# Column numbers of a one-hot read from PSUM, x split in small pieces, first loads reordered, loops written out

### Which function is being tuned?

```
ea   = edge_attr @ W_edge.T + b_edge              # 100000 x 96
msg  = relu(x[src] + ea)                          # gather of node rows
aggr = segment_sum(msg, dst, num_segments=6250)   # dst is sorted
h    = relu(((1 + eps) * x + aggr) @ W1.T + b1)
out  = layernorm(x + h @ W2.T + b2)
```

### Which lines change?

`col_f` is no tile in SBUF any more but a slice of the PSUM tile `node_ps`, which also holds the two results of the MLP; TensorE therefore waits for the one-hot of a step before it writes there. x is loaded in four parts, ahead of `dst_rows` and the weights, by ScalarE's queue, once the first indices have landed; the loads of `edge_attr` from the third chunk on wait for x. VectorE splits x in groups of 4 tiles instead of 12, as the parts arrive and before the check of `dst`; TensorE turns x as it arrives too. The first matmul of the MLP (`hidden`) moves behind the projection of a step, on ScalarE its ReLU moves behind those of the messages. The steps on TensorE, VectorE and ScalarE, and all gathers on GpSimd, are written out without hardware loops; SyncE keeps its loop.

```diff
     BLOCKS = XT + 1
-    SPLIT = 12
-    assert XT % SPLIT == 0
+    SPLIT = 4
+    PARTS = 4
+    PART = XT // PARTS
+    assert XT % SPLIT == 0 and PART % SPLIT == 0 and PART % HALF == 0
...
+            step(t, t % SLOTS, t // SLOTS + 1)
+
+    def once(eng, step, last):
+
+        for t in range(last):
             step(t, t % SLOTS, t // SLOTS + 1)
...
-        col_f = sb("col_f", [P, W])
...
+        col_f = node_ps[:, 2 * P:2 * P + W]
...
+        ROWS = FULL - FULL % 16
...
-            for s in range(SLOTS):
-                load(s * CHUNK, s, P, K)
-                if 0 < s < TURNS:
+            def load_src(s):
+
+                sp.dma_start(src_idx[s][:], src[s * CHUNK:(s + 1) * CHUNK].rearrange("(p k) -> p k", k=K)
+                             ).then_inc(src_loaded[s], 16)
...
+            def load_rest(s):
+
+                sp.dma_start(dst_idx[s][:], dst[s * CHUNK:(s + 1) * CHUNK].rearrange("(p k) -> p k", k=K)
+                             ).then_inc(dst_loaded[s], 16)
+                sp.dma_start(attr[s][:], edge_attr[s * CHUNK:(s + 1) * CHUNK, :].rearrange("(p k) f -> p k f", k=K)
+                             ).then_inc(attr_loaded[s], 16)
+
+            load_src(0)
+            sp.wait_ge(src_loaded[0], 16)
+            load_rest(0)
+            for s in range(1, SLOTS):
+                load_src(s)
+                if s < TURNS:
                     load_side(s * GROUP * CHUNK, s)
+            load_rest(1)
+            for j in range(PARTS):
+                sp.wait_ge(x_loaded[j], 16)
+            for s in range(2, SLOTS):
+                load_rest(s)
             with sp.Fori(1, ROUNDS) as i:
...
 
-            for s in range(SLOTS):
-                pool.wait_ge(src_loaded[s], 16)
-                gather(s, P, pooled(s))
-            with pool.Fori(1, ROUNDS) as i:
-                for s in range(SLOTS):
-
-                    pool.wait_ge(added, i * (2 * SLOTS) + (2 * (s - SLOTS) + 2))
-
-                    pool.wait_ge(src_loaded[s], i * 16 + 16)
-                    pool.sem_inc(pool_steps, 1)
-                    gather(s, P, K - 1 if sided(s) else K)
-            for t in range(ROUNDS * SLOTS, CHUNKS):
+            for t in range(CHUNKS):
                 s = t % SLOTS
-                pool.wait_ge(added, 2 * (t - SLOTS) + 2)
+                if t >= SLOTS:
+                    pool.wait_ge(added, 2 * (t - SLOTS) + 2)
...
-            act.dma_start(dst_rows[0:FULL, :], dst[0:FULL * CHUNK].rearrange("(t e) -> t e", e=CHUNK)
+            act.wait_ge(src_loaded[0], 16)
+            act.dma_start(eps_col[:], eps.rearrange("(a b) -> a b", a=1).to_broadcast([F, 1])
+                          ).then_inc(eps_loaded, 16)
+            x_by_row = x[0:P * XT, :].rearrange("(p j) f -> p j f", j=XT)
+            for j in range(PARTS):
+                act.dma_start(x_rows[:, j * PART:j * PART + PART, :], x_by_row[:, j * PART:j * PART + PART, :]
+                              ).then_inc(x_loaded[j], 16)
+            act.dma_start(x_rest[0:XREST, :], x[P * XT:N, :]).then_inc(x_rest_loaded, 16)
+            act.dma_start(dst_rows[0:ROWS, :], dst[0:ROWS * CHUNK].rearrange("(t e) -> t e", e=CHUNK)
+                          ).then_inc(rows_loaded, 16)
+            act.dma_start(dst_rows[ROWS:FULL, :], dst[ROWS * CHUNK:FULL * CHUNK].rearrange("(t e) -> t e", e=CHUNK)
...
-            act.dma_start(eps_col[:], eps.rearrange("(a b) -> a b", a=1).to_broadcast([F, 1])
-                          ).then_inc(bias_loaded, 16)
-            act.dma_start(x_rows[:], x[0:P * XT, :].rearrange("(p j) f -> p j f", j=XT)).then_inc(x_loaded, 16)
-            act.dma_start(x_rest[0:XREST, :], x[P * XT:N, :]).then_inc(x_loaded, 16)
...
             def one_window(t, s, uses):
                 if within(t, 3, CHUNKS + 3):
                     root(t - 3, (s - 3) % 2)
-                if within(t, 2, CHUNKS + 2):
-                    hidden(t - 2)
                 if within(t, 0, CHUNKS):
                     copy_half(t, 0)
                     copy_half(t, 1)
                 if within(t, 1, CHUNKS + 1):
                     relu_half(t - 1, (s - 1) % SLOTS, 0)
                     relu_half(t - 1, (s - 1) % SLOTS, 1)
+                if within(t, 2, CHUNKS + 2):
+                    hidden(t - 2)
+                if within(t, 1, CHUNKS + 1):
...
 
-            dve.wait_ge(rows_loaded, 32)
+            dve.wait_ge(eps_loaded, 16)
+            nc.vector.tensor_scalar(eps1_col[:], eps_col[:], 1.0, None, ALU.add).then_inc(eps_ready, 1)
+            for g in range(XT // SPLIT + 1):
+                if g < XT // SPLIT:
+                    at, n, of = P, SPLIT, x_rows[:, g * SPLIT:g * SPLIT + SPLIT, :]
+                    dve.wait_ge(x_loaded[g * SPLIT // PART], 16)
+                else:
+                    at, n, of = XREST, 1, x_rest[0:XREST, :].unsqueeze(1)
+                    dve.wait_ge(x_rest_loaded, 16)
+                to = pieces[0:at, g * SPLIT:g * SPLIT + n, :, :]
+                rest = [left[j][0:at, 0:n, :] for j in range(2)]
+                nc.vector.tensor_copy(to[:, :, 0, :], of).then_inc(parted, 1)
+                dve.wait_ge(parted, 5 * g + 1)
+                nc.vector.tensor_tensor(rest[0], of, to[:, :, 0, :], ALU.subtract).then_inc(parted, 1)
+                dve.wait_ge(parted, 5 * g + 2)
+                nc.vector.tensor_copy(to[:, :, 1, :], rest[0]).then_inc(parted, 1)
+                dve.wait_ge(parted, 5 * g + 3)
+                nc.vector.tensor_tensor(rest[1], rest[0], to[:, :, 1, :], ALU.subtract).then_inc(parted, 1)
+                dve.wait_ge(parted, 5 * g + 4)
+                nc.vector.tensor_copy(to[:, :, 2, :], rest[1]).then_inc(parted, 1)
...
             nc.vector.tensor_scalar(uncovered_i[:], widest[:], float(W), None, ALU.is_gt).then_inc(check_ready, 1)
 
-            dve.wait_ge(bias_loaded, 64)
-            nc.vector.tensor_scalar(eps1_col[:], eps_col[:], 1.0, None, ALU.add).then_inc(eps_ready, 1)
-            dve.wait_ge(x_loaded, 32)
-            for g in range(XT // SPLIT + 1):
-                at, n, of = (P, SPLIT, x_rows[:, g * SPLIT:g * SPLIT + SPLIT, :]) if g < XT // SPLIT else (
-                    XREST, 1, x_rest[0:XREST, :].unsqueeze(1))
...
         def _(pe):
 
             pe.wait_ge(ident_made, 1)
+            for g in range(XGROUPS + 1):
+                if g >= 2:
+                    pe.wait_ge(sums_begun, g - 1)
+                if g < XGROUPS:
+                    pe.wait_ge(x_loaded[g * HALF // PART], 16)
+                    for j in range(HALF):
+                        last = nc.tensor.transpose(tp[g % 2][0:F, j * P:j * P + P], x_rows[:, g * HALF + j, :],
+                                                   ident[:])
+                else:
+                    pe.wait_ge(x_rest_loaded, 16)
+                    last = nc.tensor.transpose(tp[g % 2][0:F, 0:XREST], x_rest[0:XREST, :],
+                                               ident[0:XREST, 0:XREST])
+                last.then_inc(x_turned, 1)
...
-            pe.wait_ge(bias_loaded, 64)
+            pe.wait_ge(bias_loaded, 48)
...
-            def messages(t, s, uses):
+            def hidden(v, node):
+
+                if since(v, 1):
+                    pe.wait_ge(res_ready, v + 0)
+                nc.tensor.matmul(hid[0:F, 0:W], w1_t[:], sums_t[:, bass.ds(node, W)],
+                                 start=True, stop=True).then_inc(hid_done, 1)
+            def messages(t, s, uses, node=None):
...
                     gather_side(group, s, first_block(r) - AFTER_ADD[r - 1], first_block(r))
                 if within(t, 0, CHUNKS):
                     project(t)
+                if node is not None:
+                    pe.wait_ge(window_added, t - 1)
+                    if within(t, 2, CHUNKS + 1):
+                        pe.wait_ge(onehot_made, t + 0)
+                    hidden(t - 2, node)
...
                 nc.tensor.matmul(mlp[0:W, 0:F], hid_t[:], w2_t[:], start=True, stop=True).then_inc(mlp_done, 1)
 
             def one_window(t, s, uses):
+                node = None
                 if within(t, 2, CHUNKS + 2):
                     node = pe.value_load(chunk_base_i[0:1, bass.ds(t - 2, 1)], min_val=0, max_val=TAIL)
-                    pe.wait_ge(window_added, t - 1)
-                    hidden(t - 2, node)
-                messages(t, s, uses)
+                messages(t, s, uses, node)
...
-                steps(pe, one_window, CHUNKS + 3)
+                once(pe, one_window, CHUNKS + 3)
```

More of the change, by code:

```diff
@@ L216, in build_gnn @@
         sp_steps = sem("sp_steps")
-        pool_steps = sem("pool_steps")
         act_steps = sem("act_steps")
@@ L223, in build_gnn @@
         bias_loaded = sem("bias_loaded")
-        x_loaded = sem("x_loaded")
+        x_loaded = [sem(f"x_loaded{j}") for j in range(PARTS)]
+        x_rest_loaded = sem("x_rest_loaded")
+        eps_loaded = sem("eps_loaded")
         iotas_made = sem("iotas_made")
@@ L459, in _ @@
             with act.If(spread == 0):
```

(8 more changed lines are left out.)

### Where does the old version spend its time?

How to read it: one execution, slowest core, us unless ns; L and a number is a source line. 1 busy time by engine, 2 the same in 40 slices (tenths; PEclk the granted TensorE clock), 3 DMA queues, 4 the chain that set the end, 5 groups by cost and what they waited for, 6 DMA issues and landing times.

```text
span 986.2 us, 23601 instructions
## 1 busy us (share of the span) xinstructions
PE 796.4 (81%) x6658; PEld 704.3 (71%) x6659; DVE 574.9 (58%) x2229; ACT 251.8 (26%) x604; POOL 737.3 (75%) x745
## 2 busy tenths in 40 slices
PE   0359889978979879879879879879979888898774
PEld 0248778867868768768768768768868777788674
DVE  0575666656646656646756656656656656666523
ACT  0333222212212222212212212222221221222221
POOL 5777777777777777777777777777777777777772
PEclk9979999979979989979979989998998998999975
DMA  6423434433333334434333333334433333334221
GB/s 200 112 50 83 99 95 96 98 77 81 94 78 94 96 77 97 97 77 97 92 82 89 87 84 90 94 80 95 95 79 95 88 86 90 83 95 95 48 49 22
DMA packets 100933, 86.73 MB, mean 88 GB/s; under 512 B 76322, under 2 KB 76322, under 8 KB 100724
## 3 DMA queue, kind: packets, MB, share of 16 engines
q0 software_dynamic: 23552, 36.19, 16.4%
q1 hardware_dynamic: 54432, 39.60, 15.8%
q10 hardware_dynamic: 22868, 10.15, 4.0%
HBM read 82.24 MB, written 3.61 MB: 87 GB/s over the span
## 4 chain that ended last, share of the span: by engine, by line
PE 47%; POOL 24%; issue 14%; DVE 9%; DMA 3%; ACTq 1%; DVEq 1%; POOLq 0%; ACT 0%
POOL x_src L328 24%; PE side_ps L792 20%; PE ep L773 11%; PE win L814 9%; PE tp L761 4%; DMA x_rest<-in_x 2%; PE node_ps L822 2%; DVE res L619 2%; DVE hot L578 1%; DVE onehot L593 1%; DVE sums_t L600 1%; DVE left L527 1%; DVE left L531 1%; DVEq L646 1%; DVE stats L623 0%
## 5 line engine op out<-in xcount | busy, mean ns | idle before, releaser
L328 POOL DMA_INDIRECT x_src<-in_x,src_idx x736 | 736.5, 1001 | 229.9 <-issue 221.6
L792 PE MATMUL side_ps<-pieces,hot 128*128 128x288 bf16 (+1 forms) x2254 | 313.9, 293 | 11.0 <-DVE hot L578 11.0
L792 PEld LDWEIGHTS side_ps<-pieces,hot 128*128 128x128 bf16 (+1 forms) x2254 | 224.0, 101 | 69.3 <-DVE hot L578 15.2
L773 PE MATMUL ep<-w_edge_t,attr_t 97*128 97x96 f32 x1564 | 210.0, 292 | 1.1 <-ACT attr_t L385 1.0
L773 PEld LDWEIGHTS ep<-w_edge_t,attr_t 97*128 97x128 f32 x1564 | 203.4, 209 | 7.1 <-ACT attr_t L385 5.2
L407 ACT ACTIVATE std<-mean_var,ln_eps 96x1 f32<-96x1 f32 x98 | 28.9, 295 | 662.9 <-DVE mean_var L626 662.9
L578 DVE TENSOR_SCALAR hot<-side_off 128x256 bf16<-128x256 int16 x1104 | 179.8, 252 | 2.8
L814 PE MATMUL win<-onehot,msg 128*96 128x96 f32 x1564 | 155.7, 255 | 1.9 <-DVE onehot L593 1.9
L814 PEld LDWEIGHTS win<-onehot,msg 128*96 128x96 f32 x1564 | 151.7, 172 | 4.8 <-ACT msg L394 2.1
L600 DVE TENSOR_TENSOR sums_t<-sums_t,win 96x96 f32 x98 | 24.6, 251 | 185.5 <-PE win L814 185.5
L543 DVE TENSOR_TENSOR msg<-ep,x_src 128x384 f32<-128x384 f32 x196 | 103.7, 549 | 47.3 <-DMA x_src<-in_x,src_idx 24.6
(11 more groups left out here) (68 smaller groups left out, 284.3 us busy)
## 6 DMA issues: line engine op xcount, KB each, us to landing
attr<-in_edge_attr SPq DMA_DIRECT2D x97, 384.0 KB, 3.1
x_src<-in_x,src_idx POOLq DMA_INDIRECT x736
x_win<-in_x ACTq DMA_DIRECT2D x98, 36.0 KB
out<-y ACTq DMA_DIRECT2D x98, 36.0 KB
x_rows<-in_x ACTq DMA_DIRECT2D x1, 2304.0 KB
src_idx<-in_src SPq DMA_DIRECT2D x97, 4.0 KB, 1.7
dst_idx<-in_dst SPq DMA_DIRECT2D x97, 4.0 KB
dst_rows<-in_dst ACTq DMA_DIRECT2D x1, 388.0 KB
```

The costliest lines, as they stand in the source:

```text
L328: nc.gpsimd.indirect_dma_start(out=x_src[0:pc, s, k, :], out_offset=None, in_=x, in_offset=bass.IndirectOffsetOnAxis(ap=src_idx[s][0:pc, k ...
L773: last = nc.tensor.matmul(ep[h][0:pc, j * F:j * F + F], attr_t[h][:, j * P:j * P + pc], w_edge_t[:], start=True, stop=True)
L792: last = nc.tensor.matmul(side_ps[:, c, 0:PIECES * F], hot[hot_slot(s, b)][0:at, c, :], pieces[0:at, b, :, :], start=(b == 0), stop=(b == XT))
```

### How fast was the old version?

| | |
|---|---|
| time, median of 3 | 990.91 us (989.07 to 991.48) |
| profiled execution: its own time; span in the profile | 988.05 us; 986.2 us |
| TensorE: matmul busy; weight loads busy | 796.4 us (81%); 704.3 us (71%) |
| VectorE busy | 574.9 us (58%) |
| ScalarE busy | 251.8 us (26%) |
| GpSimd busy | 737.3 us (75%) |
| chain that ended last, by engine | PE 47%, POOL 24%, issue 14%, DVE 9%, DMA 3% |

### Faster or slower?

Faster: a run takes 4.0% less time than it did.

The changed kernel takes 950.2 us (median of 4, 949.76 to 950.41) where the kernel before took 990.0 us beside it: ratio 0.9596, 95% interval 0.9579 to 0.9613, 40 us less. The profiled execution took 950.23 us, its span is 948.4 us.

What follows compares the result with a forecast made beforehand. GpSimd's gathers were taken to bound the kernel: 6.4 + 735 x 1.245 + 0.94 + 3 = 925 us, plus an 18.4 us tail makes 944 us of span, plus 4.7 us makes 949 us; range 939 to 968.

Steps and rivals of the forecast that it cites:

- The main cause: GpSimd's gathers: VectorE's node one-hot, both operands in SBUF, stretches them; col_f in PSUM ends that, most of 46 us.
- The step that one engine decides: Whole kernel: GpSimd never stops and alone sets the time; earlier starts and steps of other engines shorten nothing by themselves.
- The second half: TensorE: hidden behind the projection removes most of its 65.8 us of waiting for res, so it keeps up with faster gathers.
- The first half: TensorE, VectorE, ScalarE: earlier x, finer splits and written-out loops let them step sooner but shorten nothing by themselves.
- The first gather: Start of GpSimd's gathers: put at 6.4 us, as in the kernel before.
- Remaining stretch: Gathers during VectorE's splits of x, still stretched but in shorter pieces: 3 us, an estimate.
- 735 gaps of 0.301 us: GpSimd's issue time between gathers: about 0.30 us beside each 0.94 us gather, in the term 735 x 1.245 us.
- The tail behind the end of the last gather: End of the kernel, after the last gather ends at 925 us: stays 18.4 us, giving 944 us of span.
- 4.7 us were added from span to time: Median time over profiled span, taken from the kernel before: 944 us of span becomes 949 us.
- The other side: GpSimd held by the one-hot wherever col_f lies, plus fetch stalls from written-out code: about 995 us; slower given 0.04.

### Why was the prediction right, and where its steps were off?

The time was forecast at 949 us, with a range of 939 to 968, and measured at 950.2 us.

**The main cause holds.** GpSimd issues 736 indirect gathers one after the other and never stops. In the kernel before a gather that was issued while VectorE built the node one-hot, whose two inputs both lay in SBUF, was not done until about 0.82 us after that one-hot: up to 1.73 us instead of 0.94 us. That made the gathers 35 us longer in all. With the column numbers in PSUM none is stretched by that one-hot, GpSimd's gathers take 701.2 us instead of 736.5 us, and the time falls by 40 us. Undone alone in the changed kernel, this one line cost 29 us (979.3 us, GpSimd busy 732.7 us). With the column numbers in SBUF and the relative indices in PSUM instead it was 948.1 us: one input in PSUM is enough, whichever it is.

The Trainium skill states the same rule, on the page "SBUF — State Buffer" in the section "Who interferes with whom": a VectorE instruction with two SBUF inputs contends with a GpSimd instruction that reads SBUF, and one with at most one SBUF input, outside the two-port modes (faster modes of some VectorE operations), does not. The trace agrees: 68 of 81 gathers issued inside a one-hot took over 1.0 us before, none of 62 after.

**The step that one engine decides was too simple.** The prediction said that the earlier x and the written-out loops shorten nothing by themselves, since GpSimd never stops, and that the first MLP matmul moved behind the projection lets TensorE keep up.

The second half holds. The kernel before with the column numbers in PSUM and nothing else took 975.1 us: the last gather began 33.5 us earlier, yet the time fell by 14 us, with 71% of the chain of waits on TensorE and 34.5 us behind the start of the last gather instead of 19.3. TensorE, which starts its steps at 63 us and waits some 60 us for `res`, had little slack behind the gathers, and it was their slowness that hid this. With the MLP matmul moved as well it was 959.7 us, and 19.4 us followed the start of the last gather.

The first half fails in two ways. The changed kernel with the column numbers back in SBUF is still some 10 us faster than the kernel before: its first gather begins 3.7 us earlier, and its gathers take 4.6 us less in all. And the changed kernel with the MLP matmul back at its old place took 951.45 us, though TensorE then waited 99.1 us for `res`: the start at 44 us and the written-out steps together let TensorE keep up without the reordering. Which of these two does it stays open, as no run without the reordering has one and not the other; TensorE did 1294 matmuls from 90 to 250 us in that run and 1206 in the one with PSUM alone, so it was not only earlier but faster.

Of the 40 us, PSUM alone gives 14 and the reordering on top of it another 14 to 15; the rest is the first gather, 3.7 us earlier, and 7.0 us less of stretched gathers in the changed kernel.

**The terms of the sum.** The span was forecast at 944 us and is 948.4 us:

- The first gather was put at 6.4 us as before; it begins at 2.9 us, because its indices are now loaded with nothing else under way; it began at 6.4 to 6.6 us in every run with the old order of loads and at 2.6 to 2.9 us in every run with the new one. Missed, 3.5 us in favour.
- Remaining stretch was put at 3 us, for the splits of x. The splits cost some 2 us; most of the rest are gathers that the one-hots of the side gather hold, and all gathers are 6.4 us over 736 x 0.944 us. Missed, 3.4 us against.
- 735 gaps of 0.301 us were counted; the idle time between the gathers is 2.8 us more.
- The tail behind the end of the last gather was put at 18.4 us and is 20.3 us (the end, 948.4 us, less 927.2 + 0.94 us).
- 4.7 us were added from span to time, the difference of the median and one span before; it is 1.8 us. That error is of the other sign: the span came out 4.6 us longer than the sum had it, and 2.9 us too much were added. So it is partly luck that 949 stands so near to 950.2.

**The other side**, that GpSimd is held wherever the column numbers lie and that written-out code stalls, did not come about. No stall by written-out code shows: with the hardware loops of TensorE, VectorE and ScalarE put back into the changed kernel it was 946.85 us, the same within the intervals.

**Open.** After the change a few gathers are still long, up to 1.55 us, as the one at 835.48 us, issued while VectorE made side one-hots (`hot`, for the block of rows that is gathered on the chip). The timeline of GpSimd in the changed kernel (start, duration, instruction):

```profile
835.48 1.51 POOL L357 DMA_INDIRECT x_src<-in_x,src_idx  x1 [0.30 <-issue]
```

And that of VectorE:

```profile
835.30 1.57 DVE L607 TENSOR_SCALAR hot<-side_off 128x256 bf16<-128x256 int16 x11
```

Each of the 14 gathers over 1.0 us that begin after 60 us ended 0.79 to 0.83 us after the end of one of these side one-hots, which have a single input in SBUF. In the kernel before with the column numbers in PSUM and the MLP matmul moved, 16 of 41 gathers issued in a message add with side one-hots right behind took over 1.0 us, and none of the 38 in the other message adds. So by the traces it is the side one-hots that hold these gathers. But in the changed kernel only about one in ten of the gathers issued inside them took over 1.0 us. Why these and not the others was not tried; it is worth 4 us here. Nor is it known why the tail grew by 1.9 us.

### What carries over to other kernels?

Where GpSimd issues indirect DMAs without a pause, look for gathers longer than the median and lay VectorE's timeline beside them; an operation with both inputs in SBUF that overlaps their issue can be cured by moving its smaller or constant input to PSUM, at no cost in its own time (959 and 956 ns). Before counting on the whole gain, ask how far the next engine is behind: here it ate 20 of 34 us until its waits were shortened. And where several repairs overlap, undoing one of them in the final kernel shows only that it is not needed there (950.2 and 951.45 us); what it is worth by itself is seen by adding it to the old kernel (975.1 and 959.7 us).

### What did the runs show of the hardware?

- The conflict is one-sided here and its border is sharp. The one-hot is not lengthened by a gather under way (0.96 us with and without). Over the whole timeline of the kernel before, every gather issued between 0.3 us before a one-hot and 0.03 us into it kept its 0.94 us, and every one issued from 0.06 us on ended 0.79 to 0.83 us after the one-hot, if that was later than its own 0.94 us. So only the first moment of a gather seems to need what the one-hot holds, and the 0.82 us behind it do not. The kernel before shows both cases on GpSimd (start, duration):

```profile
148.76 0.94 POOL L328 DMA_INDIRECT x_src<-in_x,src_idx  x1 [0.30 <-issue]
157.51 1.69 POOL L328 DMA_INDIRECT x_src<-in_x,src_idx  x1 [0.30 <-issue]
```

VectorE at those places:

```profile
148.86 0.96 DVE L593 TENSOR_TENSOR onehot<-col_f,dst_rel 128x768 f32<-128x768 f32 x1
157.42 0.96 DVE L593 TENSOR_TENSOR onehot<-col_f,dst_rel 128x768 f32<-128x768 f32 x1
```

- A cast from SBUF to SBUF, with a single input, stretches a gather too: in the kernel before, one issued at 39.94 us inside a cast of the split (float32 to bf16, 39.42 to 40.21 us) took 1.09 us, and so ended 0.82 us after the cast. The one at 835.48 us above ended 0.79 us after the end of one of the side one-hots, which have a single input in SBUF too.
